# Attention kernel: query stack with four batches innermost, filled by three transfers a head

## What was changed

The innermost dimension of the query stack holds four batches in place of two, in `q2` and in the queries' scratch that the projection writes. The six groups of rows are put in another order (query parts 0, 0, 0, 1, 1, 2 against key parts 0, 1, 2, 0, 1, 0), so that one transfer fills three, two or one groups: a head's keys come in 3 transfers in place of 6. The queries of window 1 come head by head, 3 transfers each with the source row read up to three times, in place of 6 transfers for each of five ranges of heads. The first load of queries, for window 0, keeps its six transfers.

```diff
-Q_TERMS = (0, 0, 1, 1, 0, 2)
-K_TERMS = (0, 1, 0, 1, 2, 0)
+Q_TERMS = (0, 0, 0, 1, 1, 2)
+K_TERMS = (0, 1, 2, 0, 1, 0)
+RUNS = ((0, 3), (3, 2), (5, 1))
+BQ = 4
...
-                    made = made.rearrange("p (b i q) -> p b q i", b=2, i=2)
-                    out = [o.rearrange("p (b q i) -> p b q i", b=2, i=2) for o in out]
+                    made = made.rearrange("p (i q) -> p q i", i=BQ)
+                    out = [o.rearrange("p (q i) -> p q i", i=BQ) for o in out]
...
-        q2 = sb("q2", [STACK + B, HEADS, B // 2, WQ, 2], BF16)
+        q2 = sb("q2", [STACK + B, HEADS, B // BQ, WQ, BQ], BF16)
...
-        Q_RANGES = ((0, 4), (4, 8), (8, 12), (12, 14), (14, 16))
-        Q_FULL = 16 * TERMS * len(Q_RANGES)
+        def load_q_head(eng, w, h, t, n):
+            return eng.dma_start(q2[t * HD:(t + n) * HD, h, :, :, :].rearrange("r b q i -> r (b q i)"),
+                                 q_dram[w, Q_TERMS[t], h * HD:(h + 1) * HD, :].unsqueeze(0).broadcast_to([n, HD, B * WQ]))
+        Q_FULL = 16 * len(RUNS) * HEADS
...
-                for t in range(TERMS):
-                    sp.dma_start(k2[t * HD:(t + 1) * HD, u % KSLOTS, :, :].rearrange("d b k -> d (b k)"),
-                                 k_dram[K_TERMS[t], u * HD:(u + 1) * HD, :, :].rearrange("d b k -> d (b k)")
+                for t, n in RUNS:
+                    sp.dma_start(k2[t * HD:(t + n) * HD, u % KSLOTS, :, :].rearrange("r b k -> r (b k)"),
+                                 k_dram[0:n, u * HD:(u + 1) * HD, :, :].rearrange("n d b k -> n d (b k)")
...
-                    for first, end in Q_RANGES:
-                        if w + 1 < NWIN and u == min(end + 1, UNITS - 1):
-                            pool.wait_ge(c_made, 4 * (UNITS * w + end))
-                            for t in range(TERMS):
-                                load_q(pool, w + 1, first, end, t).then_inc(q_loaded, 16)
+                    for h in range(HEADS):
+                        if w + 1 < NWIN and u == min(h + 2, UNITS - 1):
+                            pool.wait_ge(c_made, 4 * (UNITS * w + h + 1))
+                            for t, n in RUNS:
+                                load_q_head(pool, w + 1, h, t, n).then_inc(q_loaded, 16)
...
-                    pe.matmul(out, q2[0:STACK, u, b // 2, :, b % 2], k2[0:STACK, u % KSLOTS, b, :], start=True, stop=False)
+                    pe.matmul(out, q2[0:STACK, u, b // BQ, :, b % BQ], k2[0:STACK, u % KSLOTS, b, :], start=True, stop=False)
...
-                                    k2[0:STACK + B, u % KSLOTS, b, c * P:(c + 1) * P], q2[:, u, b // 2, :, b % 2],
+                                    k2[0:STACK + B, u % KSLOTS, b, c * P:(c + 1) * P], q2[:, u, b // BQ, :, b % BQ],
```

More of the change, by code:

```diff
@@ L588, in _ @@
                                      mrow[STACK:STACK + B, (UNITS * w + u) % 2, :].unsqueeze(1).unsqueeze(3)
-                                     .broadcast_to([B, B // 2, WQ, 2])).then_inc(m_set, 1)
-                    for first, end in Q_RANGES:
-                        if w + 1 < NWIN and u == min(end + 1, UNITS - 1):
-                            pool.wait_ge(c_made, 4 * (UNITS * w + end))
-                            for t in range(TERMS):
-                                load_q(pool, w + 1, first, end, t).then_inc(q_loaded, 16)
+                                     .broadcast_to([B, B // BQ, WQ, BQ])).then_inc(m_set, 1)
+                    for h in range(HEADS):
[3 more added lines that the diff above has]
+                                load_q_head(pool, w + 1, h, t, n).then_inc(q_loaded, 16)
                 for c in range(VSLOTS, WQ // VQ):
@@ L633, in maxima @@
                 if pair == 0:
-                    pe.wait_ge(k_loaded[u % KSLOTS], 16 * TERMS * k_turns(w, u))
+                    pe.wait_ge(k_loaded[u % KSLOTS], 16 * len(RUNS) * k_turns(w, u))
                 if u:
```

## What the kernel has to compute

```python
q = proj(Wq, bq); k = proj(Wk, bk); v = proj(Wv, bv)
idx = jnp.clip(r[None, :] - r[:, None], -M, M) + M
content = jnp.einsum('bhqd,bhkd->bhqk', q, k)
relative = jnp.einsum('bhqd,qkd->bhqk', q, rel_k[idx])
w = jax.nn.softmax((content + relative) / jnp.sqrt(jnp.float32(hd)), axis=-1)
out = jnp.einsum('bhqk,bhkd->bhqd', w, v) + jnp.einsum('bhqk,qkd->bhqd', w, rel_v[idx])
```

## The kernel as it stood

| what | value |
|---|---|
| time, median of 3 runs | 949.38 us (948.12 to 949.69) |
| profiled execution, its span | 948.39 us, 946.7 us |
| busy: PE, DVE, ACT, POOL | 659.0, 599.8, 401.3, 275.6 us |
| TensorE waits for the first queries before line 625 | 25.6 us, once |
| relative stage, window 0 and window 1 | 161 to 190 us, 332 to 361 us |
| loop over heads, window 0 and window 1 | 190 to 303 us, 361 to 461 us |
| line 863, VectorE copy out of PSUM, a group of four queries | 692 ns |
| line 785, the same on ScalarE | 597 ns |
| line 663, eight weight loads back to back at full granted clock | 0.50 us |
| line 639 waits for keys, 190 to 303 us | 14.0 us, 4 times, longest 4.8 us |
| line 544, one of six key transfers of a head | 64 KB, 420 ns to issue, 2.3 us to landing |
| line 528, a transfer of queries on GpSimd's queue | 128 KB (18 of them) or 64 KB (12) |

### Its profile

The page is one execution under the profiler, slowest core; times in us unless marked ns, Lnnn a source line. Parts: engine busy times, 40 slices in busy tenths (PEclk is TensorE's granted clock), DMA queues, the critical chain, the costliest instruction groups (busy, mean ns, idle before and its releaser), DMA issues. The chain is left out here.

```text
span 946.7 us, 16040 instructions
## 1 busy us (share of the span) xinstructions
PE 659.0 (70%) x5839; PEld 499.3 (53%) x5840; DVE 599.8 (63%) x921; ACT 401.3 (42%) x630; POOL 275.6 (29%) x272
## 2 busy tenths in 40 slices
PE   0017761987696996888790684049999999999960
PEld 0003251965574795776560563026767677777740
DVE  6896651786783075988400445218888888888832
ACT  0126401644443262555420220117677777777720
POOL 6000020012322304211133500704444444444445
PEclk9999985588987966999896675559999999999985
DMA  9003439015533203222026910240444430400005
GB/s 236 25 33 128 152 76 181 1 40 96 95 73 70 69 2 95 74 78 76 7 64 220 371 53 1 83 133 7 144 144 144 144 140 15 144 9 8 11 29 166
DMA packets 49822, 86.09 MB, mean 91 GB/s; under 512 B 8840, under 2 KB 38880, under 8 KB 47080
## 3 DMA queue, kind: packets, MB, share of 16 engines
q1 hardware_dynamic: 40568, 66.20, 23.6%
q0 software_dynamic: 5072, 14.56, 5.8%
q10 hardware_dynamic: 4128, 4.59, 2.0%
HBM read 64.40 MB, written 20.92 MB: 90 GB/s over the span
## 5 line engine op out<-in xcount | busy, mean ns | idle before, releaser
L1234 PE MATMUL psum<-w1p,xt 128*128 128x512 f32 x552 | 153.5, 414 | 14.4 <-DVE xt L1552 14.4
L1546 DVE TENSOR_TENSOR w1p<-w1s,w1p 128x2048 fp32r<-128x2048 f32 x46 | 106.4, 2314 | 29.5 <-ACT w1p L1344 29.4
L1234 PEld LDWEIGHTS psum<-w1p,xt 128*128 128x128 f32 x552 | 99.1, 192 | 46.1 <-issue 18.4
L1155 POOL TENSOR_TENSOR w2p<-w2s,w2p 128x1024 fp32r<-128x1024 f32 x46 | 110.0, 2391 | 0.0
L873 DVE TENSOR_REDUCE negm<-ps_attn 128x2 bf16<-128x512 f32 x128 | 83.2, 685 | 40.2 <-PE ps_attn L641 39.7
L1344 ACT ACTIVATE w1p<-w1s 128x2048 fp32r (+1 forms) x46 | 88.2, 1920 | 22.2 <-DVEq L1531 12.4
L587 POOL COPY q<-mrow 8x1024 bf16<-8x1024 bf16 x32 | 33.2, 1039 | 193.2 <-ACT mrow L794 193.2
L881 DVE TENSOR_TENSOR st<-ps_attn,st 128x512 f32<-128x512 f32 x128 | 81.7, 683 | 6.9 <-PE ps_attn L663 6.6
L863 DVE COPY st<-ps_attn 128x512 f32<-128x512 f32 x64 | 44.3, 692 | 65.6 <-PE ps_attn L625 65.6
L639 PE MATMUL ps_attn<-k,q 96*128 96x256 bf16 x256 | 70.4, 303 | 15.8 <-DMA k<-k_scratch 14.9
L1234 PE MATMUL psum<-w2p,ut 128*128 128x256 f32 x552 | 78.3, 292 | 1.9 <-POOL w2p L1155 1.9
(11 more groups left out here) (196 smaller groups left out, 1142.2 us busy)
## 6 DMA issues: line engine op xcount, KB each, us to landing
w1s<-in_w SPq DMA_DIRECT2D x8, 2048.0 KB, 7.9
k<-k_scratch SPq DMA_DIRECT2D x192, 64.0 KB, 2.3
w2s<-in_w SPq DMA_DIRECT2D x8, 1024.0 KB, 10.4
rpv<-in_ext_v POOLq DMA_DIRECT2D x32, 128.0 KB, 2.7
q_scratch<-parts SPq DMA_DIRECT2D x24, 128.0 KB, 1.8
k_scratch<-parts SPq DMA_DIRECT2D x24, 128.0 KB, 1.9
wave<-in_wave_w SPq DMA_DIRECT2D x4, 760.0 KB, 15.3
xs_scratch<-zeros POOLq DMA_DIRECT2D x1, 2944.0 KB, 16.7
```

The costliest lines, as they stand in the source:

```text
L1155: pool.tensor_tensor(w2p[1][:, half, :, :], w2s[:, bass.ds(e % WSLOTS, 1), half * HC:(half + 1) * HC, :].rearrange("p o c n -> p (o c) n") ...
L1234: pe.matmul(out, x[a][c], w[b][c], start=(start and i == 0 and c == 0), stop=False)
L1546: dve.tensor_tensor(w1p[1][:, half, :, :, :], w1s[:, bass.ds(e % WSLOTS, 1), :, :].rearrange("p o c (a h n) -> p (o c) a h n", a=2, h=HALV ...
```

## Expected

The prediction blamed key waits behind query bursts in the head loop and TensorE's column gathering in the relative stage. It summed 949.4 - 17 - 7 to about 925 us and predicted 926 us, range 916 to 939.

## Measured

The kernel now needs 4.1% more time.

| | before | after |
|---|---|---|
| time, median | 948.75 us | 987.89 us (982.41 to 990.93) |
| ratio to before | | 1.041 (95% interval 1.036 to 1.047) |
| profiled execution, its span | 948.39 us, 946.7 us | 988.68 us, 987.0 us |
| 256 matmuls of the relative stage, window 0 and 1: PE busy | 28.6 and 28.6 us | 20.4 and 19.0 us |
| head loop, first to last copy on GpSimd (587, now 593), window 0 and 1 | 99.9 and 79.8 us | 120.4 and 119.5 us |

The kernel became slower. The relative stages gave back 17.8 us of TensorE's time, and the two head loops took 20.5 and 39.7 us more: +42.4 us together, against +40.3 us in the spans. Most of it lies in window 1, where no queries are loaded at all.

What follows compares the result with a forecast made beforehand.

Steps and rivals of the forecast that it cites:

- three key transfers in place of six: Head loop: keys issued in 3 x 420 ns in place of 6, among the reasons to regain nearly all of 17 us.
- The path named for a slower kernel: Scores slowed, k stalls only half cured, relative stage unchanged: 949.4 + 20 - 9, about 960 us; slower given 0.06.
- The bursts of queries: Head loop: three bursts of query transfers, about 6.2 us each, delay keys; loading head by head returns nearly all, 17 us.
- The relative stage: TensorE's 4-byte gathering sets the pace; halving the runs saves 4 to 6 us in second window, 1 to 5 in first.
- The scores at 8 bytes: Scores' matmuls read columns 8 bytes apart and fall to line 625's pace, 40 ns more for each of 512.

## Afterwards

### Why the prediction was wrong

The forecast was 926 us, range 916 to 939; the kernel took 987.89 us, 4.1% more than before.

**The step that failed: three key transfers in place of six were booked as a saving.** The forecast counted 3 issues of 420 ns in place of 6 among the reasons why nearly all of the 17 us of waits behind bursts of queries would come back. It took the bytes of a transfer to be carried as before, whatever the shape of its source. In fact 192 and 128 KB of a head's 384 KB then came from sources whose outermost dimension was 3 and 2, and two to three of the 16 DMA engines carried them: during the waits the DMA share was 0.12 to 0.18, at 49 to 57 GB/s. TensorE's waits for keys went from 14.9 to 53.2 us, and every second head from 5.4 to some 10.8 us, in both windows. This is the main cause of the measured outcome. Keys put back into six transfers, with all else of the change kept, gave 926.32 us; three transfers of the same bytes, from a source of one run of 48, 32 or 16 rows, gave 925.34 us; the three transfers put alone into the kernel before gave 1011.22 us, 62.7 us more. The path named for a slower kernel had the waits for keys half cured, not made longer.

**The bursts of queries: right in kind, and its size hangs on the keys.** The forecast was that three bursts, each costing 6.2 us through keys that queue behind them, would nearly vanish: 17 us. Loading queries head by head was worth 10.6 us with keys in six transfers (936.87 us with the layout alone, 926.32 us with both). Heads in the loading stretch then still alternated between some 8 and 5.7 us: a wait for keys of up to 1 us came at every second head, and the granted clock dropped to 0.50 behind it. With three key transfers from one run of rows these heads took 5.4 to 6.8 us, and the head loop of window 0 came from 103.8 us (layout alone) to 87.4 us, 16.4 us less: fewer key transfers did help there, about as forecast. The total did not show it, since attention started 5.5 us later there, behind writes of the keys' scratch that took 571 ns to issue in place of 433. The query transfers of a head have outermost dimensions of 3 and 2 as well; no run gave them another shape, so whether that costs time is open.

**The relative stage: right, and undersized.** The argument was that TensorE's rate there did not change with the clock, so the gathering of columns in runs of 4 bytes set it, and that runs of 8 bytes would leave the copies out of PSUM as the bound. It was given six chances in ten and some 7 us. The two stages fell from 28.6 and 28.6 to 20.4 and 19.0 us of TensorE time, 17.8 us, and ScalarE, with half of the copies, was busy 16.96 of 17 us in the second. The estimate from the copy's 692 ns (22.1 us) was somewhat high: VectorE's copies last 677 ns each but overlap, eight of them in 4.87 us, so 32 take some 19.5 us. And the first stage, booked at 1 to 5 us, no longer stays at the lower clock: it rose about 4 us in.

**The scores at 8 bytes: it happened, and cost little.** The named way to a slower kernel was that the scores' matmuls would fall to the relative stage's old pace. They did: eight weight loads in a row took 0.85 us in place of 0.50, and TensorE was busy with the scores for 71.1 us in place of 46.8. But an undisturbed head grew only from 5.44 to 5.65 us, some 7 us in all. TensorE had room for it: in 60 us of window 1 it was busy for 49.8 us before and for 57.9 us with the layout alone. With the 17.8 us of the relative stages, the layout alone made the kernel 11.7 us faster.

So with the keys left in six transfers the kernel took the forecast 926 us, but by luck, with other parts: the relative stages gave 11 us more than booked, the queries 6 less, and the scores took 7.

### What to carry to other kernels

Fewer and larger transfers are not faster by themselves: look at the outermost dimension of source and destination as the instruction carries them. Here 48, 32 or 16 rows in one dimension did well, 3 x 16 and 2 x 16 did not, and laying the scratch out so that what one transfer fetches is a single run of rows cured it, at a price where the scratch is written. Read a wait for a transfer together with the DMA share: here a share near 1 went with a transfer that queued behind others, a share of 2/16 or 3/16 with one that ran on too few engines. When a total does not move, compare it stage by stage: a gain of 7.4 us in one loop and a loss of 5.5 us ahead of it hid each other when the three transfers were taken from one run of rows. And split a change of several parts by the stage each acts in before summing it; a gain of 22 us and a loss of 62 us lay side by side here.

### What the runs showed of the hardware

- A key transfer with a source of 3 x 16 or 2 x 16 rows of 4 KB keeps two or three DMA engines busy; from 48 or 32 rows in one dimension the share reaches 0.93 at 274 GB/s. A 4 KB packet took 159 ns in the median in the first case and 209 ns in the second, so the loss is in how many run at once. Which engines are used is not in the records. The Trainium skill, "DMA: Bandwidth & Descriptors", section "Why a DMA increments its semaphore by 16 and not by 1", says that transfers of SyncE take the lowest-numbered engines; no run here shows it. An estimate by that page: 3 and 2 engines would share their first two, and each of these would carry 64 + 64 + 4 = 132 of a head's 384 KB.
- TensorE's gathering of 128 bf16 columns: in pairs of 4 bytes, 512 bytes apart, 39 matmuls took 4 us at either level of the clock (103 ns each); with columns 4 bytes apart, eight weight loads between their matmuls took 0.50 us (63 ns each); 8 bytes apart, 0.85 us (106 ns each), both at full granted clock. Four columns within 16 bytes went faster than two. The Trainium skill, "SBUF — State Buffer", section "Specifications (TRN2)", says that a 16-byte line needs at least two hits for full bandwidth; if that is read as two being enough, these readings do not agree with it for TensorE, and they decide.
- While the relative stage gathered in runs of 4 bytes, with PE recorded as busy throughout, the granted clock fell from 1.00 to 0.50 (1.2 GHz) at 338 us and stayed there to its end; with runs of 8 bytes, and PE busy 16.91 of 17 us, it stayed at 1.00 (2.4 GHz). That the gathering itself caused the fall was not tested apart from it.
